# First image taken out of the loop with its own first step, one transpose ahead of the ninth tap, and narrower outer patches in a deformable-convolution kernel

## Chip, cores and metric
One core of a Trainium2 chip. The metric is the device time of one execution in microseconds (us), the median of several runs.

## What is computed
Eight images x of 128 channels and 64 x 64 pixels, in float32, go through two layers. The reference, cut to what matters:

```python
# layer 0: group norm, then a modulated deformable 3x3 convolution (dilation 2, two offset groups), residual
om   = grouped_conv(gn(x), offset_w, offset_b)             # 2 groups x 9 taps x (dy, dx, mask)
mask = 2 * sigmoid(om[masks]);  py, px = grid + om[offsets]
val  = bilinear(gn(x), py, px) * mask                      # per tap and group
x    = x + einsum('bgckhw,ogck->bohw', val, weight)
# layer 1: group norm, then a spectral convolution, residual
xf   = rfft2(gn(x), norm='forward')                        # 32 + 32 row modes, 32 column modes
top  = einsum('bixy,ioxy->boxy', xf[:, :, :32, :32], w1);  bot = the same with the last 32 rows and w2
x    = x + irfft2(zeros with top and bot put in)
```

## The kernel before
The program has three blocks one behind the other: `build_l0` (layer 0), `build_general` (a slower form of layer 0 that runs only if an offset exceeds 2 pixels; with these inputs it is skipped), and `build_l1` (layer 1, which streams 256 MB of spectral weights). The change is in `build_l0` alone.

Layer 0 works on chunks of 8 image rows (512 pixels), `NCH` = 8 a picture, and samples in `TILES` = 9 steps an image, each shifted by half a window. Bilinear sampling is done as a matrix product: for a patch of pixels 8 rows high and 8 columns wide, a matrix of sampling weights, the outer product of a row hat and a column hat, is built and multiplied with the patch. The roles of the engines:

- DVE (VectorE): `hats` (four instructions for a chunk, lines 511 to 518) and `weights` (seven `product`s for a chunk, line 526, into `outer`); `lower_values` copies the lower half of the sampled values from PSUM (lines 487 and 493); `measure`, `moments`, `variance` and `shift` are the group statistics of the image after next; `bound` (line 498) keeps the largest offset; the addition of the residual is line 578.
- PE (TensorE): `turn_weights` (line 697) transposes the sampling weights of one tap k into one of two PSUM banks, four transposes for one turn; `sample` (line 650) multiplies patches with sampling weights; `conv` (lines 712 to 716) is the 3x3 convolution over the sampled values, one call for each tap; `maps_tap` (line 665) is one tap of the offset convolution of the next image, in tiles of 64 x 32; `sort_maps` (line 677) brings its result into pixel-major order.
- ACT (ScalarE): `weights_turned` (line 361) copies a turned bank into `samp`; `upper_values` (line 336) copies the upper half of the sampled values; `maps_bias` (line 343) adds the bias to the offset maps; `maps_sorted` (lines 354 and 355) copies the sorted maps and applies the sigmoid; `normalize` (line 326) writes the normalised image into `xpad`.
- POOL (GpSimd): `centre` (line 308) subtracts the channel means from pixel-major chunks, `root` the inverse square root of the statistics.
- SP (SyncE): issues every load and store, in a fixed order of its own with waits on semaphores (`step` at line 246).

In `sample`, 17 patches (`NPATCH`) of 4 columns each cover the 68 padded columns. A patch takes four matmuls, one for each combination of half h and offset group d, in four 64 x 64 tiles of the array; each is recorded as two instructions. The moving operand is `samp[64h.., d, 36 rows, 4 columns]`, 144 columns: 9 taps by 4 rows by 4 columns. Tap column kx (of 0, 1, 2) has its weights at columns 2 kx to 2 kx + 63 of `samp`, the rest of a row is zero, and `conv` reads `val` in just these columns. In the ninth step (t = 8) three taps are left out, 96 columns, and patches 0 to 8 of the one half are matched with 9 to 16 of the other. Three patches share a PSUM bank (group g, six groups a step), of which there are two for each half; group g waits for the copies of group g - 2 (lines 641 and 642).

The order is written out by hand on every engine: `all_images` (line 175) runs the engine's `step(b, t, prep, ahead)`, for images 0 to 5 in a loop on the engine and for images 6 and 7 in straight code. In the first step of an image (`first_step`, lines 377 and 737) the turns of chunk 1 alternate with nine taps of the offset convolution of the next image; since that convolution writes into the banks of the sampled values, it waits for their copies. Turn k waits for the copy of turn k - 2. On ACT the two bias instructions stand behind the copy of the sixth turn and ahead of the seventh. Ahead of the loop DVE does the statistics of images 0 and 1, the hats and products of chunks 0 and 1 and the hats of chunk 2, and PE the offset convolution of image 0, the statistics of image 1 and the nine turns of chunk 0.

Of the kernel before, what the change touches and what calls it, by code (L numbers as in the profile page):

```python
# [14 lines left out]
TAPS = 9  # L15
DG = 2
CG = C // DG
# [9 lines left out]
TILES = NCH + 1  # L27
# [67 lines left out]
def build_l0(nc, x, xq, wofp, bofp, wconv, c_hat, c_select, c_group, c_ident, c_fw, c_fh, c_ih, c_iw, tables, xnt, x1, fint, B):  # L95

    with ExitStack() as ctx:
# [74 lines left out]

            return PRIME + 51 * b + min(6 * t + 6, 51)

        def all_images(eng, step):
            with eng.Fori(0, B - 2) as b:
                for t in range(TILES):
                    step(b, t, True, True)
            for t in range(TILES):
                step(B - 2, t, True, False)  # L180
            for t in range(TILES):
                step(B - 1, t, False, False)
# [141 lines left out]
        def _(act):  # L324
# [32 lines left out]
            def weights_turned(n, i, taps):  # L357

                for k in taps:
                    act.wait_ge(s_turn, PRIME + banks_before(n, i) + k - taps_turned(i)[0] + 1)  # L360
                    act.activation(samp[:, :, 4 * k:4 * k + 4, 2 * (k % 3):2 * (k % 3) + W],  # L361
                                   turn_ps[bank(i, k)][:].rearrange("p (g r c) -> p g r c", g=DG, c=W), ACT.Identity).then_inc(s_ev, 1)
# [14 lines left out]
            def first_step(b):  # L377
                weights_turned(b, 1, range(2))
                scale_weights(b)
                weights_turned(b, 1, range(2, 6))  # L380
                maps_bias(b + 1, 0)
                weights_turned(b, 1, (6, 7))
                weights_turned(b, 1, (8,))
                for i in range(2):
                    maps_sorted(b + 1, 0, i)

# [42 lines left out]
                maps_sorted(0, 1, i)  # L429
            act.wait_ge(s_edge, 16 * NEDGE)  # L430
            weights_turned(0, 0, range(TAPS))
            first_rows(1)
            all_images(act, step)

        @block.vector
        def _(dve):
# [164 lines left out]
                weights(0, 0, ky)  # L601
            for c in range(NCH):
                measure(1, c)
            moments(1)
            variance(1)
            shift(1)
            bound(0, 0)
            hats(0, 1)
            hats(0, 2)
            for ky in range(3):  # L610
                weights(0, 1, ky)
            all_images(dve, step)

            dve.wait_ge(s_fm, 2 * B)
            dve.tensor_reduce(fcol[:], fmax[:], AX.X, ALU.max).then_inc(s_fl, 1)
# [9 lines left out]
        def _(pe):  # L625
            def sample(b, t, prep):

                pe.wait_ge(s_ev, PRIME + banks_before(b, t) + len(taps_turned(t)))
                mapped = t == 0 or t == 1 and prep
                if mapped:  # L630
                    pe.wait_ge(s_om, PRIME + 2 * (2 * b + 2 + t))
                pe.wait_ge(s_patch[t % 2], PRIME + patches_loaded(b, t))
                last = t == TILES - 1
                k0 = 12 if last else 0
                for i in range(9 if last else NPATCH):
                    g, slot = i // 3, i % 3
                    if slot == 0:
                        if g == 1 and mapped:
                            pe.wait_ge(s_cp, PRIME + 4 * (2 * b + 2 + t))
                            pe.wait_ge(s_sig, PRIME + 4 * (2 * b + 2 + t))  # L640
                        pe.wait_ge(s_v0, PRIME + 51 * b + max(6 * t + g - 1, 0))
                        pe.wait_ge(s_v1, PRIME + 51 * b + max(6 * t + g - 1, 0))
                        pe.sem_inc(s_pass_pe, 1)
                    for h in range(2):
                        j = i + 9 * h if last else i
                        if j == NPATCH:
                            continue
                        for d in range(DG):
                            out = v_ps[h][g % 2][CG * d:CG * (d + 1), 0:432].rearrange("p (r c) -> p r c", c=12)
                            ins = pe.matmul(out[:, k0:, 4 * slot:4 * slot + 4], patch[t % 2][64 * h:64 * h + 64, j, CG * d:CG * (d + 1)],  # L650
                                            samp[64 * h:64 * h + 64, d, k0:, 4 * j:4 * j + 4], start=True, stop=True)
                    if slot == 2 or i == NPATCH - 1:
                        ins.then_inc(s_smp, 1)

# [82 lines left out]
            def first_step(b):  # L737

                for k in range(TAPS):
                    if k % 3 == 0:  # L740
                        turn_weights(b, 1, 2 * (k // 3))
                        turn_weights(b, 1, 2 * (k // 3) + 1)
                    if k == 0:
                        sampled_copied(b, 0)
                    maps_tap(b + 1, 0, k)
                turn_weights(b, 1, 6)
                turn_weights(b, 1, 7)
                turn_weights(b, 1, 8)
                sort_maps(b + 1, 0)
# [52 lines left out]
            group_mean(0)  # L802
            group_variance(0)
            spread_mean(0)
            maps(0, 0)
            sort_maps(0, 0)
            pe.wait_ge(s_om, PRIME + 2)
            maps(0, 1)
            sort_maps(0, 1)
            group_mean(1)  # L810
            group_variance(1)
            spread_mean(1)
            for k in range(TAPS):
                turn_weights(0, 0, k)
            all_images(pe, step)
            pe.wait_ge(s_fl, 1)
            pe.transpose(x_ps[0:1, 0:128], fcol[:], ident[:]).then_inc(s_flp, 1)

# [728 lines left out]
```

## Time and profile before
| | us |
|---|---|
| median of 3 runs | 2227.15 |
| lowest and highest | 2222.78, 2230.12 |
| profiled execution, its own time | 2223.14 |
| its span, first to last instruction | 2221.0 |

The profile is of one execution. Times in it are us from the start of the span, unless marked ns. PE and PEld are TensorE's matmuls and its weight loads; the ends of matmuls are modelled and overlap the next one's start. PEclk is the granted clock as a share of the full 2.4 GHz (0.5 is the lower level, 1.2 GHz); there is no record of it ahead of its first change. "[10.64 <-DVE val L493]" behind an instruction is idle time of its engine just before it, and what ended it.

### The profile page before, as it was taken

Reading aid. Unit: us, or ns where it says so; the run is one execution under the profiler, and the core shown is the slowest. Engines: PE = TensorE matmul, PEld = TensorE weight load, DVE = VectorE, ACT = ScalarE, POOL = GpSimd, SP = SyncE. Lnnn points to the kernel's source line nnn. Section 1 sums busy time; section 2 is a strip of 40 time slices with the busy share of each in tenths; the row PEclk is TensorE's granted clock in tenths of the full one; section 3 lists DMA queues with packets and bytes.
Section 4 is the critical chain, followed back from the end, with each engine's and each line's share of the span. In section 5 each row is a group of like instructions: output and inputs, shape, how many; then the busy total and the mean of one; then the engine's idle time right before and its main releaser. Section 6 shows DMA issues by size and latency. Waiting matters only on the chain. (4 is left out here: it accounts for less than half of the span.)

```text
span 2221.0 us, 66836 instructions
## 1 busy us (share of the span) xinstructions
PE 1999.6 (90%) x28053; PEld 1560.8 (70%) x28053; DVE 1348.9 (61%) x2064; ACT 887.6 (40%) x1685; POOL 131.1 (6%) x99
## 2 busy tenths in 40 slices
PE   4799999999999999999999997988887888787798
PEld 1577677677676777676776776976666666666688
DVE  4787687687687687786776862764334343434334
ACT  2454544544544543544644542622222222222243
POOL 3110010100010000010010000000000000000000
PEclk9899999999999999999999998989999999999999
DMA  6254354355254254363343333559999999999988
GB/s 206 77 170 115 93 157 129 84 153 141 71 162 134 71 171 123 82 174 109 102 120 101 88 100 135 232 198 419 416 412 419 414 413 416 417 414 415 413 332 331
DMA packets 122648, 484.65 MB, mean 218 GB/s; under 512 B 14064, under 2 KB 48112, under 8 KB 73200
## 3 DMA queue, kind: packets, MB, share of 16 engines
q1 hardware_dynamic: 120048, 463.52, 59.5%
q0 software_dynamic: 2304, 16.78, 1.8%
q8 instruction: 235, 3.85, 0.7%
q14 instruction: 61, 0.50, 0.1%
HBM read 429.65 MB, written 50.59 MB: 216 GB/s over the span
## 5 line engine op out<-in xcount | busy, mean ns | idle before, releaser
L361 ACT ACTIVATE samp<-turn_ps 128x512 f32<-128x512 f32 x624 | 347.6, 597 | 256.9 <-PE turn_ps L697 256.5
L526 DVE TENSOR_TENSOR outer<-rowh,near 128x768 f32<-128x768 f32 (+1 forms) x464 | 376.7, 872 | 115.2 <-PE turn_ps L697 115.2
L1331 PE MATMUL l_ps<-pool,xin 128*16 128x128 f32 x8192 | 277.6, 277 | 126.4 <-DMA pool<-wspec 120.2
L697 PEld LDWEIGHTS turn_ps<-table_ident,outer 128*128 128x128 f32 x2496 | 286.8, 142 | 148.1 <-issue 109.4
L650 PE MATMUL v_ps<-samp,patch 64*64 64x144 f32 x9248 | 331.5, 286 | 25.6 <-DVE val L493 14.9
L697 PE MATMUL turn_ps<-table_ident,outer 128*128 128x128 f32 x2496 | 343.8, 277 | 7.7 <-ACT samp L361 7.4
L336 ACT ACTIVATE val<-v_ps 128x432 f32<-128x432 f32 (+1 forms) x408 | 203.3, 504 | 367.6 <-PE v_ps L650 363.9
L650 PEld LDWEIGHTS v_ps<-samp,patch 64*64 64x64 f32 x9248 | 278.3, 134 | 82.5 <-issue 79.7
L1331 PEld LDWEIGHTS l_ps<-pool,xin 128*16 128x16 f32 x8192 | 204.9, 97 | 180.6 <-DMA pool<-wspec 150.9
L1243 DVE COPY xin<-l_ps 128x512 f32<-128x512 f32 x128 | 88.6, 692 | 366.9 <-PE l_ps L1331 283.7
L493 DVE COPY val<-v_ps 128x432 f32<-128x432 f32 (+1 forms) x384 | 218.0, 581 | 90.5 <-PE v_ps L650 75.0
L715 PE MATMUL conv_ps<-val,wcs 128*128 128x384 f32 (+1 forms) x768 | 270.5, 434 | 0.0
L712 PE MATMUL conv_ps<-val,wcs 128*128 128x512 f32 x384 | 195.9, 595 | 0.5 <-ACT val L336 0.5
L716 PEld LDWEIGHTS conv_ps<-val,wcs 128*128 128x128 f32 x768 | 145.3, 189 | 62.0
L716 PE MATMUL conv_ps<-val,wcs 128*128 128x128 f32 (+1 forms) x768 | 187.9, 326 | 0.0
L1201 ACT ACTIVATE xin<-l_ps 128x256 f32<-128x256 f32 x128 | 49.0, 383 | 280.5 <-PE l_ps L1367 277.1
L308 POOL TENSOR_TENSOR stage<-xn,mu 128x512 f32<-128x512 f32 x64 | 105.9, 1655 | 891.5 <-issue 566.9
L665 PE MATMUL v_ps<-xpad,wof 64*32 64x512 f32 x2304 | 138.0, 604 | 8.0 <-ACT xpad L326 7.4
L715 PEld LDWEIGHTS conv_ps<-val,wcs 128*128 128x128 f32 x768 | 126.0, 191 | 7.6 <-issue 0.5
L1210 ACT ACTIVATE slots<-l_ps 128x512 f32<-128x512 f32 x64 | 62.7, 1063 | 137.6 <-PE l_ps L1384 137.6
L578 DVE TENSOR_TENSOR band<-conv_ps,band 128x512 f32<-128x512 f32 x64 | 44.2, 691 | 115.4 <-PE conv_ps L716 115.4
L511 DVE TENSOR_TENSOR near<-omt,base 128x1152 f32<-128x1152 f32 x64 | 86.0, 1344 | 21.0 <-ACT omt L354 21.0
(107 smaller groups left out, 1952.1 us busy)
## 6 DMA issues: line engine op xcount, KB each, us to landing
pool<-wspec SPq DMA_DIRECT2D x256, 1024.0 KB, 8.7
patch<-xn_scratch SPq DMA_DIRECT2D x288, 256.0 KB, 4.5
xn<-xq SPq DMA_DIRECT2D x64, 256.0 KB, 4.8
band<-x SPq DMA_DIRECT2D x64, 256.0 KB, 2.7
xn_scratch<-stage SPq DMA_DIRECT2D x64, 256.0 KB, 4.9
x_scratch<-band SPq DMA_DIRECT2D x64, 256.0 KB, 4.7
xin<-x_scratch SPq DMA_DIRECT2D x15, 1024.0 KB, 7.1
xraw<-x SPq DMA_DIRECT2D x7, 2048.0 KB, 8.5
```

What stands on the lines that cost most here:

```text
L308: pool.tensor_tensor(stage[c % 4][:], xn[c % 2][:].rearrange("p (a c) -> p a c", c=C), mu[:, None, :].to_broadcast([128, 4, C]), ALU.subtr ...
L336: act.activation(val[t % 2][:, k0:, 0:4, 12 * g:12 * g + n], v_ps[0][g % 2][:, 0:432].rearrange("p (k r c) -> p k r c", r=4, c=12)[:, k0:, ...
L361: act.activation(samp[:, :, 4 * k:4 * k + 4, 2 * (k % 3):2 * (k % 3) + W], turn_ps[bank(i, k)][:].rearrange("p (g r c) -> p g r c", g=DG, ...
L493: dve.tensor_copy(val[t % 2][:, :, 4:8, 12 * g:12 * g + n], v_ps[1][g % 2][:, 0:432].rearrange("p (k r c) -> p k r c", r=4, c=12)[:, :, :, ...
L526: return dve.tensor_tensor(dst, rows[:, :, :, None].to_broadcast([128, n, WIN, WIN]), cols[:, :, None, :].to_broadcast([128, n, WIN, WIN]) ...
L650: ins = pe.matmul(out[:, k0:, 4 * slot:4 * slot + 4], patch[t % 2][64 * h:64 * h + 64, j, CG * d:CG * (d + 1)], samp[64 * h:64 * h + 64, d ...
L665: ins = pe.matmul(off_ps[i][OMP * slot:OMP * (slot + 1), :], wof[CG * g:CG * (g + 1), k, :], xpad[CG * g:CG * (g + 1), at:at + 8, dx:dx + ...
L697: ins = pe.transpose(turn_ps[bank(i, k)][:, 256 * g + 128 * j:256 * g + 128 * j + 128], src, ident[:])
L712: ins = pe.matmul(out, wcs[:, k, :], val[i][:, k, :, cols], start=(k == 0), stop=False)
L715: pe.matmul(out[:, 0:8 - n, :], wcs[:, k, :], val[i][:, k, n:8, cols], start=False, stop=False)
L716: ins = pe.matmul(out[:, 8 - n:8, :], wcs[:, k, :], val[1 - i][:, k, 0:n, cols], start=False, stop=(k == 8))
L1331: ins = pe.matmul(m_ps[n % 2][32 * j:32 * j + 2 * B, q * C:(q + 1) * C], xs[n % 2][:, k, (1 - r) * B:(3 - r) * B], wt[:, k % (NB // 2), r, :],
```

## The change
`all_images` takes a function for the first step of all; image 0 is written out ahead of the loop, which now runs over images 1 to 5. In that first step PE samples chunk 0 before the statistics of image 1, ACT copies its values before it normalises image 1, and DVE copies its values before the statistics; the hats and products of chunk 1 follow, then the bound, the hats of chunks 2 and 3 and the products of chunk 2. PE gets five matmuls of 512 columns, whose result nobody reads, behind the statistics of image 0. In `first_step` the seventh turn (k = 6) goes ahead of the ninth tap, and its copy ahead of the bias. In `sample` the first and the last patch cover only the two tap columns that have weights there.

```diff
-        def all_images(eng, step):
-            with eng.Fori(0, B - 2) as b:
+        def all_images(eng, step, first=None):
+
+            (first or step)(0, 0, True, True)
+            for t in range(1, TILES):
+                step(0, t, True, True)
+            with eng.Fori(1, B - 2) as b:
...
             def first_step(b):
                 weights_turned(b, 1, range(2))
                 scale_weights(b)
-                weights_turned(b, 1, range(2, 6))
+                weights_turned(b, 1, range(2, 7))
                 maps_bias(b + 1, 0)
-                weights_turned(b, 1, (6, 7))
-                weights_turned(b, 1, (8,))
+                weights_turned(b, 1, range(7, TAPS))
...
             weights_turned(0, 0, range(TAPS))
-            first_rows(1)
-            all_images(act, step)
+
+            def first_of_all(b, t, prep, ahead):
+                upper_values(0, 0)
+                first_rows(1)
+                act.wait_ge(s_smp, sampled(0, 0))
+                first_step(0)
+
+            all_images(act, step, first_of_all)
...
             for c in range(NCH):
                 measure(1, c)
-            moments(1)
-            variance(1)
-            shift(1)
-            bound(0, 0)
-            hats(0, 1)
-            hats(0, 2)
-            for ky in range(3):
-                weights(0, 1, ky)
-            all_images(dve, step)
+
+            def first_of_all(b, t, prep, ahead):
+                lower_values(0, 0)
+                moments(1)
+                variance(1)
+                shift(1)
+                hats(0, 1)
+                for ky in range(3):
+                    weights(0, 1, ky)
+                bound(0, 0)
+                for c in (2, 3):
+                    hats(0, c)
+                for ky in range(3):
+                    weights(0, 2, ky)
+
+            all_images(dve, step, first_of_all)
...
-                            out = v_ps[h][g % 2][CG * d:CG * (d + 1), 0:432].rearrange("p (r c) -> p r c", c=12)
-                            ins = pe.matmul(out[:, k0:, 4 * slot:4 * slot + 4], patch[t % 2][64 * h:64 * h + 64, j, CG * d:CG * (d + 1)],
-                                            samp[64 * h:64 * h + 64, d, k0:, 4 * j:4 * j + 4], start=True, stop=True)
+                            out = v_ps[h][g % 2][CG * d:CG * (d + 1), 0:432].rearrange("p (y r c) -> p y r c", y=3, c=12)
+                            src = samp[64 * h:64 * h + 64, d].rearrange("p (y r) c -> p y r c", y=3)
+                            x0, x1 = 4 * (j == NPATCH - 1), 12 - 4 * (j == 0)
+                            ins = pe.matmul(out[:, k0 // 12:, x0:x1, 4 * slot:4 * slot + 4], patch[t % 2][64 * h:64 * h + 64, j, CG * d:CG * (d + 1)],
+                                            src[:, k0 // 12:, x0:x1, 4 * j:4 * j + 4], start=True, stop=True)
...
                     if k == 0:
                         sampled_copied(b, 0)
+                    if k == 8:
+                        turn_weights(b, 1, 6)
                     maps_tap(b + 1, 0, k)
-                turn_weights(b, 1, 6)
                 turn_weights(b, 1, 7)
                 turn_weights(b, 1, 8)
                 sort_maps(b + 1, 0)
...
             spread_mean(0)
+            for _ in range(5):
+                pe.matmul(conv_ps[:], ident[:], samp[:, 0, 0:8, 0:64], start=True, stop=True)
             maps(0, 0)
...
             sort_maps(0, 1)
-            group_mean(1)
-            group_variance(1)
-            spread_mean(1)
             for k in range(TAPS):
                 turn_weights(0, 0, k)
-            all_images(pe, step)
+
+            def first_of_all(b, t, prep, ahead):
+                sample(0, 0, True)
+                group_mean(1)
+                group_variance(1)
+                spread_mean(1)
+                first_step(0)
+
+            all_images(pe, step, first_of_all)
```

## Rows read from the trace of the kernel before

**Rows 1.** The page, busy time of the tensor engine.

```profile
PE 1999.6 (90%) x28053; PEld 1560.8 (70%) x28053; DVE 1348.9 (61%) x2064; ACT 887.6 (40%) x1685; POOL 131.1 (6%) x99
```

**Rows 2.** Windows: length, busy by engine (instructions), granted clock, DMA share, GB/s.

```profile
67.90:101.12 33.22, 21.60 (x332) 14.47 (x332) 25.43 (x30) 13.85 (x27) 2.28 (x2) 0.85 0.20 49
...
607.09:623.83 16.74, 16.66 (x203) 12.97 (x202) 14.18 (x19) 8.67 (x16) 2.18 (x1) 1.00 0.46 127
1129.99:1146.80 16.81, 16.66 (x203) 12.97 (x202) 13.52 (x18) 7.97 (x15) 1.74 (x1) 1.00 0.50 127
...
1361.70:2221.00 859.30, 705.47 (x11783) 614.45 (x11781) 368.96 (x704) 240.19 (x419) 8.70 (x16) 0.98 0.92 373
```

**Rows 3.** Groups by form over the whole span: busy us, mean ns, idle before.

```profile
L650 PE MATMUL v_ps<-samp,patch 64*64 64x144 f32 x8704 | 316.0, 289 | 24.3 <-DVE val L493 14.9 <-issue 2.3 <-ACT samp L361 1.9
...
L493 DVE COPY val<-v_ps 128x432 f32<-128x432 f32 x320 | 193.9, 607 | 90.1 <-PE v_ps L650 75.0
...
L650 PE MATMUL v_ps<-samp,patch 64*64 64x96 f32 x544 | 15.5, 248 | 1.2 <-DVE val L487 0.4
```

**Rows 4.** Timeline of PE, 24 to 107 us: start, length, instruction.

```profile
24.71 10.75 PE L665 MATMUL v_ps<-xpad,wof 64*32 64x512 f32 x144 [7.41 <-ACT xpad L326]
...
38.86 7.99 PE L665 MATMUL v_ps<-xpad,wof 64*32 64x512 f32 x144
48.27 2.04 PE L677 MATMUL v_ps<-select,om 128*128 128x108 f32 x16 [1.43 <-ACT om L343]
...
59.32 7.48 PE L697 MATMUL turn_ps<-table_ident,outer 128*128 128x128 f32 x36
...
80.25 5.22 PE L650 MATMUL v_ps<-samp,patch 64*64 64x144 f32 x88 [10.64 <-DVE val L493]
85.39 1.09 PE L697 MATMUL turn_ps<-table_ident,outer 128*128 128x128 f32 x8
...
89.17 1.09 PE L697 MATMUL turn_ps<-table_ident,outer 128*128 128x128 f32 x8
...
101.12 5.12 PE L650 MATMUL v_ps<-samp,patch 64*64 64x144 f32 x136
```

**Rows 5.** Timeline of DVE and POOL, 56 to 80 us.

```profile
56.17 0.16 DVE L451 COPY gs<-x_ps 128x1 f32<-128x1 f32 x1 [0.68 <-PE x_ps L722]
...
59.64 0.16 DVE L463 TENSOR_SCALAR gs<-x_ps 128x1 f32<-128x1 f32 x1 [1.39 <-PE x_ps L730]
...
62.26 1.27 POOL L308 TENSOR_TENSOR stage<-xn,mu 128x512 f32<-128x512 f32 x1 [0.66 <-issue]
...
63.56 0.29 DVE L466 COPY mu<-x_ps 128x128 f32<-128x128 f32 x1 [3.71 <-POOL stage L308]
...
64.15 0.75 DVE L498 TENSOR_REDUCE fmax<-omt 128x1 f32<-128x576 f32 x1
...
64.82 1.35 DVE L511 TENSOR_TENSOR near<-omt,base 128x1152 f32<-128x1152 f32 x1
...
70.01 1.35 DVE L511 TENSOR_TENSOR near<-omt,base 128x1152 f32<-128x1152 f32 x1
...
74.26 5.36 DVE L526 TENSOR_TENSOR outer<-rowh,near 128x768 f32<-128x768 f32 x7
```

**Rows 6.** Timeline of DVE in the sampling of a middle step (it begins at 511.16).

```profile
511.36 0.69 DVE L578 TENSOR_TENSOR band<-conv_ps,band 128x512 f32<-128x512 f32 x1 [2.61 <-PE conv_ps L716]
512.19 1.34 DVE L493 COPY val<-v_ps 128x432 f32<-128x432 f32 x2
513.92 1.34 DVE L493 COPY val<-v_ps 128x432 f32<-128x432 f32 x2 [0.39 <-PE v_ps L650]
```

**Rows 7.** Timeline of the end of an image's first step.

```profile
585.99 1.26 ACT L343 ACTIVATE om<-v_ps,bof 128x512 f32<-128x512 f32 x2 [2.25 <-PE v_ps L665]
...
587.80 0.66 PE L697 MATMUL turn_ps<-table_ident,outer 128*128 128x128 f32 x4 [0.97 <-ACT samp L361]
...
588.29 1.94 PE L677 MATMUL v_ps<-select,om 128*128 128x108 f32 x16
```

## The prediction

> **What bounds the kernel now.** I read the page first: the tensor engine (PE) is busy 90% of the span [rows 1]. An average over stages says little, so the second view is the windows by stage. The first stage (normalisation and deformable convolution of eight images) ends at 1361.7 us; the spectral stage behind it takes 859.3 us at 373 GB/s and a DMA share of 0.92 [rows 2]. The change touches nothing there, so whatever the first stage saves moves that block forward, and no more. Within the first stage a step in the middle of an image takes 16.74 us and PE is busy for 16.66 of them, while VectorE (DVE) has 14.18 and ScalarE (ACT) 8.67 [rows 2]. PE's own instructions set the pace there. The exception is the beginning: from 67.90 to 101.12 us (33.22 us, one step) PE is busy 21.60 us at a mean granted clock of 0.85 [rows 2], with one idle stretch of 10.64 us that ends with a DVE copy [rows 4]. Behind it 88 sampling matmuls take 5.22 us, 59 ns each, where 136 take 5.12 us, 38 ns each, in the next step [rows 4]: after idling PE runs at the lower of its two clock levels for about 5 us.
>
> **Part 1, the first image in an order of its own.** Before, DVE does the group statistics of image 1, both hats of chunks 1 and 2, and the products of chunk 1, and only then copies out the first sampled values; PE has both banks full and stands. The change puts the copies first. What sets the new time is found by following each engine.
> PE: the offset convolution of image 0 begins at 24.71 and its second half is sorted from 48.27, done at 50.3 [rows 4]. The five filler matmuls go into the 7.41 us of idling ahead of 24.71. Nothing shows them; five of 512 columns at the price of the warm offset convolution's columns cannot be read directly, so bounds: they end before 24.7 and cost nothing, or they run wholly at the low level and push the start back by some 1.5 us. Their yield is read from two equal groups of 144 matmuls, 10.75 us for the first and 7.99 for the second [rows 4]: 2.8 us. So the nine turns can begin at 50.3 - 2.8 = 47.5 (they no longer wait for the statistics of image 1), where before they began at 59.32. They and their copies took 67.90 - 59.32 = 8.6 us at low clock; I take 7 and have sampling begin at 54.5 and end at 59.6.
> DVE and POOL: the statistics follow, two small matmuls and a few small vector instructions each way, about 3.3 us, so 62.9. But the copy of the means waits for POOL, which finishes the last chunk of image 0 at 63.53 (62.26 + 1.27), and it starts at 63.56 [rows 5]. POOL's chunks hang on loads and stores in SyncE's (SP's) queue whose order and waits stay as they are up to there, so this time stays. It is what is late next: the earlier clock and the earlier sampling are both hidden behind it, with 0.6 us to spare.
> Then the shift, at 64.2. The bound (0.75 us) is moved behind; the four instructions of hats take 70.01 - 64.82 = 5.2 us with one of them stretched [rows 5], to 69.4; the first two of seven products (5.36 us for all [rows 5]) about 1.8, to 71.2. There PE can turn the first bank of chunk 1: before it did so at 85.39. From there to the next sampling took 101.12 - 85.39 = 15.7 us [rows 4]. PE will have idled some 9 us again, so I add the price of the low level: 88 x (59 - 38) ns = 1.9 us for the 5 us seen, 2.2 for this mixture. The step then begins at 71.2 + 15.5 + 2.2 = 89.0 in place of 101.12: **12.1 us saved**.
> DVE has to finish the hats of chunks 2 and 3 by then, which stand ahead of the products of chunk 2: 74.8 + 0.75 + 2 x 4.25 (74.26 - 70.01 [rows 5]) = 84.0, then products, the last pair of which waits for the ninth turn at about 86.5, to 89.4. First copy wanted: 90.0. It fits with 0.6 us; if one stretched instruction comes on top it is late by 0.5. Of the moved step every issue counts: SP's four patch loads for chunk 2 and a store and a load of pixels now come right behind 63.6 us, into a queue that stood idle there before; ACT's five normalisations still stand behind the shift and end by 68, before the map taps read them; POOL's second chunk of image 1 comes earlier and may stretch one hat instruction. Bounds of this part: 14.3 (no clock loss) and 8 (loss of 2.5, means or products late by 1.5).
>
> **Part 2, the unrolled image.** Image 0 leaves the loop. The step 1129.99 to 1146.80, in code outside the loop, takes 16.81 us against 16.74 inside it [rows 2]; eight steps cost **0.6 us**. One trip round the loop is gone, at most 0.5 us the other way; I take 0.1.
>
> **Part 3, outer patches.** For the first and last of 17 column patches the matmuls cover two of three tap columns, 96 columns in place of 144; what is skipped is never read by the convolution. The price is in the trace, since the ninth step of each image has matmuls of 96 columns: 248 ns against 289 [rows 3], 41 ns less per instruction. A patch has four array tiles that run beside one another and two instructions each, so 0.08 us for an outer patch. Less than that is possible: DVE needs 607 ns for a bank [rows 3], and the copies come as 512.19 and 513.92 in a chain, the third bank's matmuls waiting for the first bank's copy. Yet DVE idles 0.39 us before 513.92, for PE [rows 6]; a first bank full 0.08 earlier is copied 0.08 earlier, since the band addition ends at 512.05 and the copy began at 512.19 [rows 6]. So both outer patches count: 64 steps x 2 = 128, less 7 (second step of seven images, where the second bank waits for the map copies), less 4 around the first and last image's first steps, where other waits are longer: 117 x 0.08 = **9.4 us**. The ninth step saves nothing: its outer patches share their slot with an inner one of the other half. Bounds: 4.7 (only the last patch counts) and 10.2.
>
> **Part 4, the seventh turn ahead of the ninth tap.** Now the ninth turn waits 0.97 us for a copy that stands behind the two bias instructions on ACT, and the sort starts at 588.29 [rows 7]. After the change ACT copies the seventh bank during the ninth tap, but the maps end later by the turn, 0.44 us, and by one more change between the two tile shapes. Three taps and two turns take 89.17 - 85.39 = 3.78; the taps are 3 x 7.99 / 9 = 2.66 and the turns 0.87 [rows 4], so a change and its return cost 0.25. The bias ends at 587.25 + 0.69 = 587.94 and the sort follows at 588.0: 0.2 to 0.3 saved where the gap promised 1.0. What is late next is the bias. Seven images: **1.6 us**, bounds 0 and 3.
> The Trainium skill (TensorEngine Tiling (Array Packing), Key Properties) says that a change of tiling mode drains the engine. That speaks against this part, and the 0.25 us agrees with it; were changes free as a reading of the gap alone has it, the part would give about 3.4 us.
>
> **Sum.** 12.1 - 0.6 + 0.1 + 9.4 + 1.6 = 22.6 us. The profiled execution took 2223.14 us (span 2221.0), so 2200.5 by it; the median of the runs shown is 2227.15, 4.0 above, so 2204.5 by that. I take 2203.
>
> **Rivals.**
> *Evictions pace the sampling.* If the copies, not the matmuls, set a sampling step, the first outer patch saves nothing and the last little. For it: the third bank always waits for a copy. Against it: DVE's 0.39 us of waiting for PE [rows 6]. Worth 5 to 7 us less: 2209. Chance 0.13.
> The Trainium skill (TensorEngine Tiling (Array Packing), PSUM Bottleneck) says that after a tiling speedup the copy out of PSUM may be the bound; by that rule alone the result would be this rival's.
> *The first step's gain is half.* The means or DVE's products come late, and the low clock lasts longer; 6 us less: 2209 as well. Chance 0.12.
> *The first step gains more*, because PE's idling is short enough to keep its clock: 2201. Chance 0.08.
> *The reshaped operand is slower.* All sampling matmuls, not only the outer ones, are now written with tap row, row, column in place of row, column. If that third level reaches the engine and costs time, it costs in 8 x (8 x 17 + 9) = 1160 patches of two instructions each. The decision point is 22.6 / 2320 = 9.7 ns per instruction, 3% of 289. At 20 ns it would be 46 us: 2227 - 23 + 46 = 2250. Against it: for full patches the levels can be merged, and the number of elements is no larger. Chance 0.03.
> *The change does next to nothing*: the first step's wait returns in full elsewhere and the evictions pace the rest, about 2221. Chance 0.03.
>
> **Numbers.** A measurement of this kernel tells apart 0.3%, 6.7 us. The forecast has the remaining 0.61. The range 2193 to 2213 reaches from all upper bounds (14.3 + 10.2 + 3 = 27, taken from the lower profiled time) to the sum of the lower ones (8 + 4.7 = 12, from the median). Faster 0.93, the same 0.04, slower 0.03.
>
> **What would show it.** Sampling of chunk 1 of image 0 should begin near 89 us, first stage ending near 1339. The copy of the means should still start at 63.5; if it comes later, part 1 was mis-sized there. A middle step should take 16.58 us; 16.66 means that only one outer patch counts, 16.74 that evictions pace it. L650 should show 144 columns still at about 289 ns; more means the reshaped operand. In the first step of an image the wait before the ninth turn should be gone and one for the bias stand before the sort. I would be wrong if the spectral stage changed its 859 us or if the first step's wait came back in the second.

## The result and the profile after

The changed kernel takes 2212.68 us (median of 8 runs, 2207.19 to 2221.29) against 2226.36 (8 runs) for the kernel before. The ratio is 0.9947, with a 95% interval from 0.9928 to 0.9967: 11.8 us gained by the ratio. The forecast was 2203, a gain of 24 us by the medians and 22.6 by its sum: about twice what came, and the time lies at the upper end of the range, 2213. The profiled execution took 2211.01 us, its span is 2209.2 (before 2221.0).

First the page's row of the tensor engine, which answers to [rows 1].

```profile
PE 1993.5 (90%) x28063; PEld 1554.6 (70%) x28063; DVE 1343.2 (61%) x2064; ACT 884.8 (40%) x1685; POOL 125.4 (6%) x99
```

The windows by stage answer to [rows 2], with the same columns: the first step of all, the first step of image 2, a middle step, the spectral stage.

```profile
55.08:89.72 34.64, 22.84 (x338) 13.82 (x339) 28.91 (x41) 14.67 (x27) 9.63 (x7) 0.80 0.40 108
391.62:414.25 22.63, 19.93 (x333) 12.15 (x333) 14.25 (x18) 11.24 (x23) 1.27 (x1) 1.00 0.37 97
595.40:611.98 16.58, 16.51 (x203) 12.89 (x202) 14.18 (x19) 8.61 (x16) 1.43 (x1) 1.00 0.48 128
1348.40:2209.20 860.80, 707.07 (x11783) 615.82 (x11781) 368.83 (x704) 240.48 (x419) 8.70 (x16) 0.98 0.92 373
```

Chunk 1 of image 0 is sampled from 89.72 instead of 101.12, and a middle step takes 16.58 instead of 16.74, both close to what was forecast. Yet the first stage ends at 1348.40, 13.3 us earlier and not 22.6. The loss is in the second row. Two such steps of the kernel before:

```profile
569.28:590.16 20.88, 19.82 (x333) 12.54 (x333) 13.93 (x18) 10.98 (x22) 2.10 (x1) 1.00 0.38 103
1058.84:1079.43 20.59, 19.56 (x334) 12.18 (x333) 14.63 (x18) 11.74 (x24) 1.37 (x1) 1.00 0.37 103
```

The first of these is the first step of image 3, the second that of image 6, in straight code. Image 2's took 20.85, so a step that was to become shorter is 1.8 us longer. The timeline of DVE and then of PE at the beginning of that step shows by what; the residual addition (line 587) is the last instruction of image 1.

```profile
391.29 0.69 DVE L587 TENSOR_TENSOR band<-conv_ps,band 128x512 f32<-128x512 f32 x1 [1.64 <-PE conv_ps L734]
394.46 1.12 DVE L502 COPY val<-v_ps 128x432 f32<-128x432 f32 x2 [2.48 <-issue]
...
391.62 1.62 PE L668 MATMUL v_ps<-samp,patch 64*64 64x96 f32 x48 [0.37 <-issue]
395.17 1.86 PE L668 MATMUL v_ps<-samp,patch 64*64 64x144 f32 x48 [1.93 <-DVE val L502]
```

DVE stands 2.48 us with nothing to wait for ("issue"), and PE, whose first two banks are full, stands 1.93 us for DVE's first copy. Between the two DVE instructions lies the loop's jump back. In the trace's records DVE's next instruction follows the end of its branch by 2.72 to 2.98 us at the four jumps of the new loop; in the kernel before it followed by 0.23 to 0.27 at all five.

Length of the first steps, from one sampling of a chunk 0 to that of the chunk 1, read from the timeline of PE (us):

```
image             1      2      3      4      5      6      7
before        21.50  20.85  20.88  21.04  21.34  20.59  11.87
after         20.34  22.63  22.85  22.52  23.71  20.29  11.71
```

Image 6 is in straight code in both, and image 1 is entered without a jump after the change. Over image 6's step the loop's images had 2.7 us of excess before (five of them) and 10.6 after (images 2 to 5 nearly alone): 7.9 us lost.

### The profile page after: what moved, and what is told of

The parts are those of the page before. It is cut to its first block and busy times, and to the rows that moved or that the text cites. A ratio compares the mean times of both kernels' runs of the same rounds, so it can differ in the third digit from the quotient of the medians.

```text
span 2209.2 us, 66403 instructions
## 1 busy us (share of the span) xinstructions
PE 1993.5 (90%) x28063; PEld 1554.6 (70%) x28063; DVE 1343.2 (61%) x2064; ACT 884.8 (40%) x1685; POOL 125.4 (6%) x99
## 5 line engine op out<-in xcount | busy, mean ns | idle before, releaser
L535 DVE TENSOR_TENSOR outer<-rowh,near 128x768 f32<-128x768 f32 (+1 forms) x464 | 371.0, 860 | 106.9 <-PE turn_ps L715 106.7
L668 PE MATMUL v_ps<-samp,patch 64*64 64x144 f32 (+1 forms) x9248 | 320.3, 281 | 24.5 <-DVE val L502 13.3
L668 PEld LDWEIGHTS v_ps<-samp,patch 64*64 64x64 f32 x9248 | 272.0, 133 | 81.5 <-issue 79.7
L312 POOL TENSOR_TENSOR stage<-xn,mu 128x512 f32<-128x512 f32 x64 | 100.2, 1566 | 888.7 <-issue 625.8
```

The source lines that it names most:

```text
L312: pool.tensor_tensor(stage[c % 4][:], xn[c % 2][:].rearrange("p (a c) -> p a c", c=C), mu[:, None, :].to_broadcast([128, 4, C]), ALU.subtr ...
L535: return dve.tensor_tensor(dst, rows[:, :, :, None].to_broadcast([128, n, WIN, WIN]), cols[:, :, None, :].to_broadcast([128, n, WIN, WIN]) ...
L668: ins = pe.matmul(out[:, k0 // 12:, x0:x1, 4 * slot:4 * slot + 4], patch[t % 2][64 * h:64 * h + 64, j, CG * d:CG * (d + 1)], src[:, k0 // ...
```

## The experiments

Theory A: DVE's instructions are fetched in blocks, and how its loop lies against them decides what a jump back costs; part 2 moved the loop's code. Rival B: the order of image 0 or the smaller number of trips shifts some load, store or POOL operation into the first steps. In the texts on record the numbered forms of A are ways in which the blocks could decide it: A3 says that a loop touching four blocks is dear and one touching three is cheap, A4 that only a loop beginning near a block's end is dear. The `sem_inc` instructions in the padded kernels count on a semaphore that nobody waits on. Their place is behind the statistics of image 0 on DVE, ahead of the loop.

**All images in straight code.**

```diff
-            with eng.Fori(1, B - 2) as b:
+            for b in range(1, B - 2):
```

> The changed kernel with images 1 to 5 in straight code as well, so that no engine has a back edge. Theory A (VectorE's jump back to the loop's start costs 2.8 us in the changed kernel against 0.23 before, and the tensor engine stands 2.2 to 3.4 us for it in the first step of images 2 to 5): those four steps fall from 22.5 to 23.7 us to about 20.3, the span by some 10 us, to about 2199. Rival B (the new order or the narrower patches themselves make these steps longer, whatever the loop): they stay at 22 to 24 us and the time at about 2209. Straight code should cost 0.07 us a step, 45 steps, 3 us, under both.

Measured: 2199.53, ratio 0.9885 (0.9868 to 0.9902). First steps of images 1 to 6: 20.29, 20.51, 20.29, 20.29, 20.29, 20.43. Image 2's, and DVE at its beginning:

```profile
391.86:412.38 20.52, 19.97 (x334) 12.53 (x333) 14.79 (x18) 11.67 (x24) 1.28 (x1) 1.00 0.40 105
...
391.97 0.69 DVE L587 TENSOR_TENSOR band<-conv_ps,band 128x512 f32<-128x512 f32 x1 [1.64 <-PE conv_ps L734]
392.89 1.27 DVE L502 COPY val<-v_ps 128x432 f32<-128x432 f32 x2 [0.22 <-PE v_ps L668]
```

Without jumps the whole excess is gone, with the same order of work and the same loads. That speaks for A, but a B that needs the loop is not out. Straight code takes out PE's jump as well: in the changed kernel PE stands 0.30 to 0.57 us ("issue") ahead of the first sampling of images 2 to 5, here not at all.

**32 increments ahead of the loop.**

```diff
             keep_scale(0)
+            for _ in range(32):
+                dve.sem_inc(s_pass, 1)
             hats(0, 0)
```

> The changed kernel with 32 semaphore increments on VectorE ahead of the loop, at a place where it idles for 18 us; nothing waits for them. They only move the loop's code on that engine by 32 instructions. If the cost of the jump depends on where the loop's code lies (theory A1), it falls from 2.8 us to a few tenths and the time by about 8 to 10 us, to about 2200. If the jump is dear because of what stands in the loop or ahead of it (A2), nothing moves: 2.8 us and about 2209.

Measured: 2205.55, ratio 0.9912 (0.9898 to 0.9927); first steps of images 2 to 5: 21.09, 21.09, 20.76, 20.99. DVE's jump costs 0.23 to 0.29 us:

```profile
397.51 0.69 DVE L587 TENSOR_TENSOR band<-conv_ps,band 128x512 f32<-128x512 f32 x1 [1.64 <-PE conv_ps L736]
399.17 1.34 DVE L502 COPY val<-v_ps 128x432 f32<-128x432 f32 x2 [0.96 <-PE v_ps L670]
```

Thirty-two more instructions make the kernel about 8 us faster by the ratios of the two. B has no way to say this. The first steps stay 0.5 to 0.8 us above the 20.29 of straight code, where PE itself stands ("issue") once more. The profiled execution, 2209.08, has one sixth step of 22.06 us in image 1, ahead of which DVE waited 2.62 us for a late load of x; whether the others had one isn't known.

**Parts 3 and 4 without the first image's parts.** The kernel before with the narrower patches and the seventh turn.

```diff
+                            x0, x1 = 4 * (j == NPATCH - 1), 12 - 4 * (j == 0)
...
+                    if k == 8:
+                        turn_weights(b, 1, 6)
...
-                turn_weights(b, 1, 6)
```

> The kernel before with the outer patches and the seventh turn ahead of the ninth tap, without the part on the first image. By the forecast's terms 9.4 and 1.6 us are saved: a ratio of about 0.995, a middle step of 16.59 us and first steps of images 1 to 5 some 0.5 us under those of before. If instead these two parts lengthen the first steps (rival B), they come out at 22 to 23 us here too and the ratio is about 1.0.

Measured: 2213.98, ratio 0.9947 (0.9933 to 0.9961). Middle steps 16.59, first steps of images 1 to 5 20.49 to 20.83, jumps 0.23. These two parts give 11.8 us alone: as much as the whole change, so that the first image's parts, 11.4 us at sample time, net nothing on top.

**The kernel before with 104 increments.** They move the old loop to where a block theory puts it like the new one.

```diff
+            for _ in range(104):
+                dve.sem_inc(s_pass, 1)
```

> The kernel before with 104 semaphore increments on VectorE ahead of the loop, in its wait for the first maps. They put the loop's last branch at about the distance from a multiple of 128 instructions that it has in the changed kernel. A1: the jump back goes from 0.23 us to 2 to 3 us, the first steps of images 1 to 5 grow by about 2 us each and the time by some 8 to 10 us. A2: no change beyond what 104 short instructions cost if their cover is too small (under 1 us).

Measured: 2235.20, ratio 1.0041 (1.0027 to 1.0055); first steps of images 1 to 5: 23.34, 22.93, 24.43, 22.83, 22.86; jumps 2.72 to 3.04 us.

```profile
574.06 0.69 DVE L578 TENSOR_TENSOR band<-conv_ps,band 128x512 f32<-128x512 f32 x1 [1.64 <-PE conv_ps L718]
577.35 1.12 DVE L493 COPY val<-v_ps 128x432 f32<-128x432 f32 x2 [2.60 <-issue]
```

Nothing of the change is in this kernel, and it has its loss. A is shown by both directions; which positions are dear is open still.

**Straight code without the five fillers.**

```diff
-            for _ in range(5):
-                pe.matmul(conv_ps[:], ident[:], samp[:, 0, 0:8, 0:64], start=True, stop=True)
```

> The kernel with all images in straight code, without the five filler matmuls. By the forecast the earlier clock is hidden behind the copy of the means: the first group of 144 matmuls takes 10.75 us in place of 8.0, the sampling of chunk 0 begins some 3 us later and then ends at about 63, so the copy of the means (64.5) slips by nothing to 1.5 us and the first step of chunk 1 with it. Time within 1.5 us of the straight kernel's 2199.5. If the fillers were worth their full 2.8 us, it would be 2202.

Measured: 2203.72, ratio 0.9912 (0.9898 to 0.9926). The offset convolution takes 9.92 us in place of 7.99. Chunk 1 is sampled from 90.92, with the fillers from 88.98: by the traces they are worth 1.9 us there. The ratios lie 6 us apart, but their intervals touch and the two kernels were not run side by side. In the traces the last sampling step begins 4.7 us later; the other 2.8 come in later steps (sixth steps, the second step of image 7), and no run shows that they belong to the fillers. DVE's copy of the means, without and with them:

```profile
66.38 0.29 DVE L475 COPY mu<-x_ps 128x128 f32<-128x128 f32 x1 [0.29 <-issue]
```
```profile
63.90 0.29 DVE L475 COPY mu<-x_ps 128x128 f32<-128x128 f32 x1 [0.29 <-issue]
```

In neither is it POOL that ends the wait (its last chunk is done at 63.35 and 64.79): the statistics' own chain does. The fillers are not hidden.

**Straight code, the load of x one step earlier.** In the straight kernel some sixth steps (t = 5) were up to 0.9 us longer than the others, and in the changed kernel DVE waits ahead of them for the load (its rows stand further down).

```diff
-                if ahead and t == 3:
+                if ahead and t == 2:
```

> The kernel with all images in straight code, with the load of the image after next issued one step earlier (t = 2 in place of 3). In the sixth step (t = 5) of images 0 to 5 VectorE copies late, in part because its statistics wait for this load and in part because GpSimd's subtraction stretches one of its instructions by 1.07 us. If the load is the cause, these steps fall from 16.7 to 17.6 us to 16.65 and the time by some 2 us. If the stretching is, they keep their scatter and the time its value (2199.5).

Measured: 2195.94, ratio 0.9871 (0.9856 to 0.9886), the best of all. The sixth steps of images 1 to 6 take 16.65 to 16.73 (straight: up to 17.19), image 0's 16.65 (17.59). By the ratios it is 3.1 us below the straight kernel, but the intervals just overlap and the two were not run side by side; the steps of the traces account for about 2.

**Part 4 alone.**

```diff
+                    if k == 8:
+                        turn_weights(b, 1, 6)
...
-                turn_weights(b, 1, 6)
```

> The kernel before with only the seventh turn ahead of the ninth tap. Forecast: 0.2 to 0.3 us in each of seven first steps, 1.6 us in all, too little for the time (about 2223) but to be read in the first step of image 6, in straight code: 20.59 us before, 20.35 by the forecast; 19.6 if the whole 0.97 us of waiting were saved; 20.59 or more if the two extra changes of tile shape eat it up.

Measured: 2222.67, ratio 0.9989 (0.998 to 0.9999). Image 6's first step, 20.59 before:

```profile
1059.97:1080.42 20.45, 19.91 (x333) 12.06 (x332) 14.78 (x18) 11.74 (x24) 1.30 (x1) 1.00 0.38 104
```

0.14 us an image, 1.0 for seven; the time is barely apart from the kernel before.

**4 increments.** As above with `range(4)`.

> The changed kernel with 4 semaphore increments on VectorE ahead of the loop, where 32 brought the jump from 2.8 to 0.23 us. Counted in recorded instructions its branch moves from 126 to 2 past a multiple of 128. If what matters is that the branch is among the last of a block of 128 (the code comes in packets of that size on one queue), the jump is cheap here as well; if the distance needed is larger, it is still 2.8 us.

Measured (one run): 2233.91; first steps of images 2 to 5: 26.57, 25.97, 26.41, 25.80.

```profile
393.31 0.69 DVE L587 TENSOR_TENSOR band<-conv_ps,band 128x512 f32<-128x512 f32 x1 [1.64 <-PE conv_ps L736]
398.82 1.12 DVE L502 COPY val<-v_ps 128x432 f32<-128x432 f32 x2 [4.82 <-issue]
```

With four instructions more the span is 22.7 us longer (2231.9 against 2209.2). The four first steps account for 13.0 of it; 5.6 lie behind the last sampling step, in a single run, and are not shown to belong to the jump. The records show two waits: 2.75 to 3.03 us at the jump, and 2.2 us more a few instructions on. Two packets of instructions of 8192 bytes come in there, at 394.41 and 397.1. So the loop's first instructions end one block, and a block is taken to be one such packet: 128 instructions at the width of 64 bytes that the Trainium skill gives (Vector Engine (DVE) Microarchitecture Reference, Instruction fetch and dispatch).

**Nine fillers in PE's wait ahead of the turns,** on the best kernel, behind the statistics of image 1 (their result is read by nobody).

```diff
+                for _ in range(9):
+                    pe.matmul(conv_ps[:], ident[:], samp[:, 0, 0:8, 0:64], start=True, stop=True)
                 first_step(0)
```

> The straight kernel with the earlier load, and with nine matmuls of 512 columns whose result nobody reads in the tensor engine's wait between the statistics of image 1 and the turns of its chunk 1 (8 to 10 us in which it stands). At 0.85 us each they fill 7.7 us and end before the products are ready. If the low clock after that wait costs about 2 us, as the forecast had it, the stretch from the first turn to the sampling of chunk 1 shrinks from 17.2 to about 15.5 us and the time from 2195.9 to about 2194. If the stretch is bound by VectorE's products instead, it stays at 17 us and the time too.

Measured: 2198.84, ratio 0.9885 (0.9867 to 0.9904): no gain. From the first turn to the sampling of chunk 1, in the straight kernel and in this one:

```profile
71.56:88.98 17.42, 17.02 (x197) 8.80 (x197) 17.21 (x20) 8.06 (x16) 1.70 (x1) 0.88 0.02 8
```
```profile
73.13:88.65 15.52, 15.12 (x197) 7.96 (x197) 15.31 (x17) 7.97 (x16) 1.33 (x1) 1.00 0.02 8
```

The granted clock rises from 0.88 to 1.00 and the stretch is 1.9 us shorter, close to the price of the low level that the forecast added. It comes to nothing. The turns began 1.6 us later, since POOL's subtraction came 1.7 us later and held up the means, and a DVE instruction behind them was stretched by 1.1. And the second step grew to 19.04 us (straight: 17.14): DVE, busy 15.31 of these 15.52, ends the products of chunk 2 at 92.1 only. It is the next bound.

**Only the unrolled image,** in the old order.

```diff
-            with eng.Fori(0, B - 2) as b:
+            for t in range(TILES):
+                step(0, t, True, True)
+            with eng.Fori(1, B - 2) as b:
```

> The kernel before with image 0 written out ahead of the loop in the old order, and nothing else. Counted in recorded instructions, and with the edge of a block of 128 where the kernel with 4 increments showed it (64 past a multiple), VectorE's loop would begin 87 into a block and its 326 instructions touch four blocks. Block theory (A3: the jump is cheap if the loop lies in three blocks, dear if it needs a fourth): jump 2.7 us or more, first steps of images 1 to 5 some 2 us longer, time about 2232. If only the last few places of a block are dear (A4): 0.23 us and about 2225.

Measured: 2231.01, ratio 1.0028 (1.0018 to 1.0038); jumps 2.72 to 2.97; first steps of images 1 to 6: 20.60, 22.63, 22.85, 23.20, 22.75, 20.58.

```profile
571.53 0.69 DVE L580 TENSOR_TENSOR band<-conv_ps,band 128x512 f32<-128x512 f32 x1 [1.64 <-PE conv_ps L718]
574.60 1.12 DVE L495 COPY val<-v_ps 128x432 f32<-128x432 f32 x2 [2.38 <-issue]
```

Writing one image out, with no other change, costs 6 us. This is the part that the forecast priced at 0.5. (Its loop begins as far into DVE's code as the changed kernel's; a place within a block named in the expectation was miscounted.)

**56 and 80 increments.** Two more places for the loop, chosen to part "touches four blocks" from "begins near the end of a block".

> The changed kernel with 56 semaphore increments: by the same count the loop on VectorE begins 49 into a block and touches three. A3 and A4 alike: jump 0.23 us, first steps of images 2 to 5 near 21 us.

Measured (one run): 2203.85; jumps 0.23 to 0.29; first steps of images 2 to 5: 21.09, 20.76, 20.82, 21.09.

> The changed kernel with 80 semaphore increments: the loop begins 73 into a block, far from its end, and touches four. A3: jump 2.7 us or more, first steps of images 2 to 5 near 22.5 us. A4: 0.23 us and near 21 us.

Measured (one run): 2208.5; jumps 2.72 to 2.98; first steps 22.12, 22.26, 22.05, 23.75.

```profile
391.73 0.69 DVE L587 TENSOR_TENSOR band<-conv_ps,band 128x512 f32<-128x512 f32 x1 [1.64 <-PE conv_ps L736]
394.91 1.12 DVE L502 COPY val<-v_ps 128x432 f32<-128x432 f32 x2 [2.49 <-issue]
```

The kernels with a loop together, by the records of DVE. A trip of the loop is 326 of them. The place of the block's edge, 64 past a multiple of 128 (give or take one), was set by the second wait of the kernel with 4 increments; 56 and 80 were run after that.

```
kernel                  records ahead  start in block  blocks touched  jump, us
before, and with parts 3, 4       81              17               3  0.23-0.27
32 increments                     345              25               3  0.23-0.29
56 increments                     369              49               3  0.23-0.29
80 increments                     393              73               4  2.72-2.98
after, unrolled alone             313             121               4  2.72-2.98
before, 104 increments            185             121               4  2.72-3.04
4 increments                      317             125               4  2.75-3.03, then 2.2
```

Three blocks are cheap, four are dear: the loop touches three from a start of about 58 or less (58 + 326 is 384, three blocks). A start of 73 is nowhere near a block's end and as dear as 121, so it isn't the nearness to an end. The page's queue of instruction packets (packets, MB, share) agrees; these rows are of the changed kernel, of 32 increments, and of the kernel before with 104:

```profile
q14 instruction: 61, 0.50, 0.1%
```
```profile
q14 instruction: 42, 0.34, 0.0%
```
```profile
q14 instruction: 87, 0.71, 0.1%
```

With 32 increments no packet of this queue comes between 353 and 1066 us: the whole loop stays at hand. In the changed kernel five come on every trip, three of them within about 6 us behind the jump (392.39, 394.88 and 397.32 in the first). A reading that fits is that four blocks are held and the next one is fetched ahead, past the loop's end, so that a loop in four has lost its first when it jumps, and that such a jump then fetches the others anew as well; what is held was not measured by itself.

The Trainium skill (Runtime: NRT & Kernel Launch, Instruction fetch mechanics) says that a taken branch to code outside what is held must wait for a fetch; every dear jump here agrees, at 2.7 to 3.0 us. It gives blocks of 16 KiB, 256 instructions, and two of them held. By that rule a loop of 326 would be cheap wherever it touches only two such blocks, and with the edge at either multiple that would make the start of 80 increments or that of the changed kernel cheap. Neither is; the packets of 8192 bytes decide.

## Why the prediction was right or wrong

Where the first stage's gain went, from the starts of the steps in both traces (us, gained):

```
                                                   forecast  measured
chunk 1 of image 0 sampled earlier                     12.1      11.4
outer patches                                           9.4       9.7
seventh turn, 7 images                                  1.6       1.0
straight code for image 0                              -0.6      -0.5
jumps round DVE's loop                                 +0.1      -7.9
sixth steps, scatter                                      -      -1.1
the rest (second step of image 0, ninth steps)            -      +0.6
first stage, last sampling step begun                  22.6      13.2
```

The spectral stage took 860.80 instead of 859.30, so the spans differ by 11.8.

**The step that failed** is in part 2: "One trip round the loop is gone, at most 0.5 us the other way; I take 0.1." It priced the trips by the rows of before, where a trip was cheap, and took this price to be the loop's own. It was a property of where the code lay. The other four trips, which the text leaves untouched, became 2.5 to 2.7 us dearer at the jump, and some 2 us of it reached PE each time. The rule that the prediction states for moved steps, that every instruction counts, was not applied to the instructions' own places. With the jumps taken out (straight code) the ratio gives 25.6 us against the 24 forecast. In it are the 2.7 us of excess that the loop had before and 2.3 us that PE stood behind its own jumps, less some 2.8 for forty more steps in straight code at 0.07. With the unrolling alone the ratio gives -6. Of the rivals none named this; "the first step's gain is half" lies near the result's time, but for a reason that did not occur: that gain came to 11.4 of 12.1. The ends of the range don't follow from their own terms either: 27 off the lower profiled time is 2196 and 12 off the median is 2215, where 2193 and 2213 stand. The measured time lies inside both.

**Part 1** held nearly to the step. From the timeline of PE:

```profile
17.75 6.40 PE L825 MATMUL conv_ps<-samp,table_ident 128*128 128x512 f32 x10
25.38 8.01 PE L683 MATMUL v_ps<-xpad,wof 64*32 64x512 f32 x144 [1.23 <-ACT xpad L330]
...
72.39 1.97 PE L715 MATMUL turn_ps<-table_ident,outer 128*128 128x128 f32 x8 [10.08 <-DVE outer L535]
...
89.72 1.89 PE L668 MATMUL v_ps<-samp,patch 64*64 64x96 f32 x48
```

The fillers end before the convolution, whose 10.75 us [rows 4] become 8.01: 2.7 of the 2.8 forecast. It begins at 25.38 and not at 24.71, as it does within 0.1 us in the kernel without fillers, so about 2.1 of the 2.8 arrive behind it. The turn came at 72.39 in place of 71.2 and PE's idling was 10.08. In this run POOL was 1 us late (copy of the means at 64.53 behind it, forecast 63.5); in the straight kernel, with the same code there, the chain had 63.90, 71.56 and 88.98, and the forecast 89.0. Wrong was "hidden behind it, with 0.6 us to spare": in the straight kernel the statistics' chain ended at 63.9, behind POOL's 63.35, so there is nothing to spare and an earlier start counts. Which of the two is last changes from trace to trace; in the changed kernel's own it was POOL. Right in the sum, since the two times were so close; the run without fillers shows what the clock was worth, 1.9 us. "2.2 for this mixture" was measured at 1.9.

**Part 3** held. The forms of the sampling matmuls after, against [rows 3]:

```profile
L668 PE MATMUL v_ps<-samp,patch 64*64 64x144 f32 x7680 | 280.5, 287 | 20.0 <-DVE val L502 13.3 <-ACT val L340 0.6 <-issue 0.4
...
L668 PE MATMUL v_ps<-samp,patch 64*64 64x96 f32 x1504 | 65.2, 253 | 4.4 <-issue 1.6 <-ACT samp L365 1.6 <-DVE val L496 0.5
...
L668 PE MATMUL v_ps<-samp,patch 64*64 64x64 f32 x64 | 4.9, 230 | 0.0
```

144 columns still take 287 ns, so the reshaped operand costs nothing: that rival is out. Third to eighth steps are 0.16 us shorter each (48 x 0.16 = 7.7), second steps of images 1 to 6 0.08 and the last 0.25 (0.7), first steps of seven 0.16 (1.1), image 7's third 0.24 more: 9.7. Both outer patches count, as taken; evictions do not pace the sampling, and that rival is out as well. The second step of image 0, which was given nothing, is 0.3 longer: DVE's products of chunk 2 end at 91.4 only, and its first copy follows 1.6 us behind the start of the sampling. The forecast had named this case, a stretched instruction on top. The ninth steps save nothing by the patches, as said (24.63 in image 6 of both).

**Part 4** was over-sized: 0.14 us an image where "0.2 to 0.3" was taken. The mechanism is as forecast, in the last row below the sort waits for the bias and no longer for a copy, against [rows 7]:

```profile
904.81 0.60 PE L715 MATMUL turn_ps<-table_ident,outer 128*128 128x128 f32 x4
905.90 2.04 PE L695 MATMUL v_ps<-select,om 128*128 128x108 f32 x16 [0.49 <-ACT om L347]
```

**The sixth steps** were not in the forecast. One of 17.48 us, against 16.59 for its neighbours:

```profile
470.31 1.29 DVE L449 BATCH_NORM_STATS2 stats<-xraw 128x6 f32<-128x512 f32 x2 [0.65 <-DMA xraw<-x]
...
475.76 6.43 DVE L535 TENSOR_TENSOR outer<-rowh,near 128x768 f32<-128x768 f32 x7
482.12 0.68 DVE L587 TENSOR_TENSOR band<-conv_ps,band 128x512 f32<-128x512 f32 x1
...
478.47 1.57 POOL L312 TENSOR_TENSOR stage<-xn,mu 128x512 f32<-128x512 f32 x1 [14.57 <-issue]
```

The load is late by 0.65 us and the seven products take 6.43 instead of 5.36 [rows 5], one of them stretched while POOL's subtraction runs. Before, such steps lost up to 0.9 us as well; with the load earlier they are at most 0.08 us above their neighbours. Moving POOL's work was not tried.

## What to carry to other kernels

An instruction moved, added or written out ahead of a loop on an engine can change what the loop's jump costs, for every trip, by where the code falls: price it from both sides, and look for "issue" idle time behind the jump. A few idle instructions ahead of the loop, or straight code, take it back; an empty engine queue at the jump is what exposes it. When a profile of before shows a cheap trip, that is a row of this layout, not of the loop.

## What the hardware did that was not expected

- A jump back costs DVE 0.23 us or 2.7 to 3.0, and at worst 4.82 us of idle time, and a few instructions ahead of the loop decide: with 313 records DVE stood 2.48 us, with 317 4.82 us, and with 345 only the 0.96 us that PE's matmuls took.
- ACT has the same, and it was hidden in the kernel before. There its loop of 310 records lies 47 records in: start 111 by the same edge, four blocks. Its first own instruction follows the branch by 2.79 us in the trace (403.06 to 405.85), but five normalisations of 0.8 us, issued before the jump, keep it busy to 406.8. In the changed kernel it lies 229 in: start 37, three blocks, and 0.27 us. This is why that queue has 61 packets in both, and 42 when both loops are cheap.
- PE's own jump is not free either. In the kernels before, after, and with 32 and 56 increments the loop's first instruction on PE comes 3.4 to 3.9 us behind the branch. Matmuls already issued cover most of it, but PE still stands 0.23 to 0.75 us ahead of the first sampling behind each of these jumps, and not at all in straight code. The increments on DVE don't change that.
- Each stretched product in the changed and the straight kernel is longer by 1.07 to 1.11 us, and a POOL subtraction that began 0.04 to 0.73 us ahead of it runs beside it. The Trainium skill (SBUF — State Buffer, Who interferes with whom) says that a DVE instruction with two inputs in SBUF contends with a GpSimd instruction that reads SBUF, and that the lock is exclusive. The products (two inputs, `rowh` and `near`) agree: POOL's subtraction ends 1.20 to 1.25 us behind the start of the stretched product, however early it began, as if it had first waited for the product ahead and the next product had then waited for it. More products overlap a subtraction without being stretched; there POOL's ends later, as if it alone had waited.
